# Identity matrix built on GpSimd from one-hot columns, with a new order of the first loads and of the low products

## The chip, the cores and the metric

One Trainium2 chip, the same program on all 8 of its cores, each on 4 of the 32 batch rows. The metric is device microseconds of the slowest core, the median of several runs. The kernel before takes 78.39 us (three runs, 78.21 to 78.42). One execution was taken by the hardware profiler; all rows below are from that one.

## The reference

Everything is float32. Shapes: x is 32 x 256 x 128; 8 heads of 64.

```python
def attn(x, Wqkv, Wo):                       # D = 64, H = 8
    q, k, v = split(einsum('bte,fe->btf', x, Wqkv))   # by head
    q, k = q + pe, k + pe                    # sinusoidal position table
    scores = einsum('bhtd,bhsd->bhts', q, k) / sqrt(D), causal mask
    return einsum('btf,ef->bte', softmax(scores) @ v, Wo)

def ffn(x, w, w1, w2, bias):
    return tanh(x @ w @ w1 @ w2 + bias)

x = x + layernorm(attn(layernorm(x)))
x = x + layernorm(ffn(layernorm(x)))
```

## The kernel before, in words

Each core has 4 batch rows of 256 tokens (two tiles of 128). The work is cut into 16 units: a unit is one pair of heads of one batch row. Each engine has its whole instruction list written out by hand; engines meet only at semaphores, and every engine takes its list strictly in order. So whatever stands behind a waiting instruction on an engine waits too.

The start, which the change touches, goes like this for batch row 0:

- **Loads.** SP's queue issues, in this order: tile 0 of x (L269), weight piece 0 (`load_w`, L267), the position table `pe` (L271), weight pieces 1 and 2, the mask, the x of row 1 (`load_x`, L264), piece 3, then what is needed later. ScalarE's queue issues tile 1 of x (L291) and the 64 KB identity (L292). Pieces 0 and 1 are 128 x 256 floats and hold the query and key columns of pairs 0 and 1; pieces 2 and 3 are twice as wide (pairs 2 and 3; the value columns).
- **First layer norm.** VectorE (DVE) takes mean and variance and adds eps (L623). GpSimd (POOL) raises to the power -0.5 (`make_rstd`, L472). DVE scales tile 0 (L651), ScalarE (ACT) scales tile 1 (L303).
- **Transposition.** TensorE (PE) turns both tiles with the identity as an operand (`turn_x`, L935), having first waited for the identity's load.
- **Splitting.** A float32 product is made as three products of rounded operands: high x high, low x high and high x low. ACT rounds the turned x (`keep_x_hi`, L307), DVE subtracts for the low part (`keep_x_lo`, L667). ACT rounds each weight piece (`round_w`, L298); the low piece `w_lo` is the difference, by DVE for piece 0 (L570) and by POOL for pieces 1 to 3 (L456). The tuple `W_LO_BY` says who makes which.
- **Queries and keys.** `make_qk` does six products per unit: for each of the two halves a high x high (L946) and a low-weight product (L947), then, after a wait for the low x, two products with low x (L951). For row 0 it waits for the low weight piece before the first of them. DVE adds the position table on the way out of PSUM (`keep_qk`, L678).
- **Scores.** `make_scores` (L968), then DVE finds the row maximum (`row_max`, L690), ACT exponentiates (L325), POOL, DVE or ACT scales.

DVE's list begins: the first norm, `take_w_rest(0)`, `keep_x_lo(0)`, `keep_qk(0)`, `stats_x(1)` (L606, needs the x of row 1), `keep_qk(1)`, `take_moments("x", 1)`, `row_max(0)`. POOL's begins: four memsets, `make_rstd("x", 0)`, `take_w_rest(1)`, `take_w_rest(2)`. ACT's begins: `norm_x_first`, `round_w(0)`, `keep_x_hi(0)`, `round_w(1)`, `round_w(2)`, `round_w(3)`, `exps(0)`. PE's begins: 19 warm-up products, `turn_x(0)`, 3 more, `make_qk(0)`, `make_qk(1)`, `make_scores(0)`, `make_qk(2)`, `make_scores(1)`.

Of the kernel before, what the change touches and what calls it, by code (L numbers as in the profile page):

```python
# [7 lines left out]
ALU = mybir.AluOpType  # L8
# [6 lines left out]
P = 128  # L15
# [19 lines left out]
    "dve",  # L35
)
VALS_BY = ("act", "act", "act", "act", "act", "act", "dve", "act")
W_LO_BY = ("dve", "pool", "pool", "pool")
X_HI_BY = ("act", "dve", "act", "dve")
XN_BY = ("none", "pool", "pool", "pool")  # L40
FUSED_BY = ("act", "dve")
# [21 lines left out]
def share(by, i):  # L63

    return by[:i + 1].count(by[i])


def constants(T, D):
    pos = np.arange(T, dtype=np.float32)[:, None]
    div = np.exp(np.arange(0, D, 2, dtype=np.float32) * np.float32(-np.log(10000.0) / D))  # L70
    ang = (pos * div.astype(np.float32)).astype(np.float32)
    pe = np.stack([np.sin(ang), np.cos(ang)], axis=-1).reshape(T, D).astype(np.float32)
    pe_t = np.concatenate([pe.T, pe.T], axis=0)
    causal = np.where(np.arange(P)[None, :] <= np.arange(P)[:, None], 0.0, MASKED).astype(np.float32)
    return np.ascontiguousarray(pe_t), np.ascontiguousarray(causal), np.eye(P, dtype=np.float32)


def build_block(nc, x, w_qkv_t, w_o_t, w_ffn, bias, out, H):
    B, T, E = x.shape
    D = w_o_t.shape[0] // H  # L80
# [8 lines left out]
    SC = T + P  # L89
    assert E == P and TT == 2 and 2 * D == P and PAIRS == 4 and UNITS == len(SCALED_BY)  # L90

    pe_np, mask_np, ident_np = constants(T, D)
    pe_dram = nc.inline_tensor(pe_np, name="pe_table").ap()
    mask_dram = nc.inline_tensor(mask_np, name="causal_mask").ap()
    ident_dram = nc.inline_tensor(ident_np, name="identity").ap()

    x_dram = x.rearrange("b (t p) e -> p b t e", p=P)
    out_dram = out.rearrange("b (t p) e -> p b t e", p=P)
# [1 line left out]
    with ExitStack() as ctx:  # L100
        def sb(name, shape, dt=F32):
            return ctx.enter_context(nc.sbuf_tensor(name, shape, dt))

        def sem(name):
            return ctx.enter_context(nc.semaphore(name))
# [7 lines left out]
        piece_of_pair = [0, 1, 2, 2]  # L113
        w_raw = sb("w_raw", [P, 3 * F])
        w_hi = sb("w_hi", [P, 3 * F], F32R)
        w_lo = sb("w_lo", [P, 3 * F], F32R)
# [5 lines left out]
        bias_rows = sb("bias_rows", [P, E])  # L122
        pe = sb("pe", [P, T])
        mask = sb("mask", [P, 2 * P])
        ident = sb("ident", [P, P])
        warm = sb("warm", [P, 256], BF16)
        half_power, eps, touched = (sb(n, [P, TT]) for n in ("half_power", "eps", "touched"))

        def each(name, shape, dt=F32, n=B):
# [3 lines left out]
        xt_hi, xt_lo = each("xt_hi", [P, T], F32R), each("xt_lo", [P, T], F32R)  # L133
# [10 lines left out]
        x_loaded, stored = [sem(f"x_loaded{b}") for b in range(B)], sem("stored")  # L144
        x_first_loaded = [sem(f"x_first_loaded{t}") for t in range(TT)]
        w_in = [sem(f"w_in{i}") for i in range(len(w_pieces))]
        ident_in, pe_in, mask_in, wo_in, ffn_in, bias_in = (
            sem(n) for n in ("ident_in", "pe_in", "mask_in", "wo_in", "ffn_in", "bias_in"))

        constants_set, warm_set = sem("constants_set"), sem("warm_set")  # L150
        w_hi_made, fused_pe, first_summed, first_mean_made, first_centered = (
            sem(n) for n in ("w_hi_made", "fused_pe", "first_summed", "first_mean_made", "first_centered"))
# [4 lines left out]
        x_turned, x_lo_kept, vals_made = (sem(n) for n in ("x_turned", "x_lo_kept", "vals_made"))  # L157
# [29 lines left out]
        def qk_place(u):  # L187
            return banks[:, QK_BANK[u], :]
# [34 lines left out]
        def qk_columns(p, a):  # L223
            return slice((2 * p + a) * P, (2 * p + a + 1) * P)
# [22 lines left out]
        def columns(t):  # L247
            return slice(t * P, (t + 1) * P)
# [12 lines left out]
        @block.sync  # L261
        def _(sp):
            def load_x(b):
                sp.dma_start(x_in[b][:, :, :], x_dram[:, b, :, :]).then_inc(x_loaded[b], 16)  # L264

            def load_w(i):
                sp.dma_start(w_raw[:, w_pieces[i]], w_qkv_t[:, w_pieces[i]]).then_inc(w_in[i], 16)  # L267

            sp.dma_start(x_in[0][:, 0, :], x_dram[:, 0, 0, :]).then_inc(x_first_loaded[0], 16)  # L269
            load_w(0)  # L270
            sp.dma_start(pe[:, :], pe_dram).then_inc(pe_in, 16)  # L271
            load_w(1)
            load_w(2)
            sp.dma_start(mask[:, P:2 * P], mask_dram).then_inc(mask_in, 16)
            load_x(1)
            load_w(3)
            sp.dma_start(w_ffn_sb[:, :, :], w_ffn).then_inc(ffn_in, 16)
            load_x(2)
            load_x(3)
            sp.dma_start(wo[:, :, :], w_o_t.rearrange("(c f) e -> f c e", f=P)).then_inc(wo_in, 16)  # L280
            sp.dma_start(bias_rows[:, :], bias.unsqueeze(0).to_broadcast([P, E])).then_inc(bias_in, 16)
            for b in range(LAST):
                sp.wait_ge(out_made[OUT_BY[b]], share(OUT_BY, b))
                sp.dma_start(out_dram[:, b, :, :], x2[b][:, :, :]).then_inc(stored, 16)
            sp.wait_ge(tile_out_made, TT)
            sp.dma_start(out_dram[:, LAST, 1, :], x2[LAST][:, 1, :]).then_inc(stored, 16)
            sp.wait_ge(stored, 16 * (LAST + TT))

        @block.scalar
        def _(act):  # L290
            act.dma_start(x_in[0][:, 1, :], x_dram[:, 0, 1, :]).then_inc(x_first_loaded[1], 16)  # L291
            act.dma_start(ident[:, :], ident_dram).then_inc(ident_in, 16)  # L292
            act.wait_ge(constants_set, 2)
            nc.scalar.activation(touched[:, :], eps[:, :], ACT.Exp)

# [151 lines left out]
        def _(pool):  # L447
# [3 lines left out]
            nc.gpsimd.memset(mask[:, 0:P], 0.0).then_inc(mask_in, 16)  # L451
            pool.wait_ge(constants_set, 2)

            def take_w_rest(i):
                pool.wait_ge(w_hi_made, i + 1)
                nc.gpsimd.tensor_tensor(w_lo[:, w_pieces[i]], w_raw[:, w_pieces[i]], w_hi[:, w_pieces[i]].bitcast(F32),  # L456
                                        ALU.subtract).then_inc(w_lo_made["pool"], 1)
# [10 lines left out]
            def make_rstd(name, b, t=None):  # L468
                n, by = norms[name], EPS_BY[name]
                pool.wait_ge(n["eps_added"][by[part(b, t)]], share(by, part(b, t)))  # L470
                one = slice(0, TT) if t is None else slice(t, t + 1)
                nc.gpsimd.tensor_tensor(n["rstd"][:, b, one], n["var_eps"][:, b, one], half_power[:, one], ALU.pow  # L472
                                        ).then_inc(n["rstd_made"], 1)
# [33 lines left out]
            def scale_probs(u):  # L507
# [4 lines left out]
                    ins = nc.gpsimd.tensor_tensor(some, some, inv, ALU.mult)  # L512
                ins.then_inc(scaled["pool"], 1)

            make_rstd("x", 0)
            take_w_rest(1)
            take_w_rest(2)
            add_eps("x", 1)
            make_rstd("x", 1)
# [47 lines left out]
        def _(dve):  # L567
# [97 lines left out]
            def keep_x_lo(b):  # L665
                dve.wait_ge(x_hi_kept[X_HI_BY[b]], share(X_HI_BY, b))
                nc.vector.tensor_tensor(xt_lo[b][:, :], x_turned_place(b), xt_hi[b][:, :].bitcast(F32), ALU.subtract  # L667
                                        ).then_inc(x_lo_kept, 1)
# [5 lines left out]
            def keep_qk(u):  # L674
                if u == 0:
                    dve.wait_ge(pe_in, 16)
                dve.wait_ge(qk_made, u + 1)
                nc.vector.tensor_tensor(qk[u][:, :, :], qk_place(u).rearrange("p (a t) -> p a t", a=2),  # L678
                                        pe[:, :].unsqueeze(1).to_broadcast([P, 2, T]), ALU.add).then_inc(qk_kept, 1)
# [105 lines left out]
            norm_x_first()  # L785
            take_w_rest(0)
            keep_x_lo(0)
            keep_qk(0)
            stats_x(1)
            keep_qk(1)  # L790
# [127 lines left out]
        def _(pe_eng):  # L918
            mm = nc.tensor.matmul
# [5 lines left out]

            def turn_x(b):
                if b == 0:
                    pe_eng.wait_ge(ident_in, 16)
                    pe_eng.wait_ge(x_first_normed_dve, 1)
                else:  # L930
                    pe_eng.wait_ge(xn_made[XN_BY[b]], share(XN_BY, b))
                for t in range(TT):
                    if b == 0 and t == 1:
                        pe_eng.wait_ge(x_first_normed_act, 1)
                    ins = nc.tensor.transpose(x_turned_place(b)[:, columns(t)], xn[b][:, t, :], ident[:, :])  # L935
                ins.then_inc(x_turned, 1)

            def make_qk(u):
                b, p = u // PAIRS, u % PAIRS
                pe_eng.wait_ge(x_hi_kept[X_HI_BY[b]], share(X_HI_BY, b))  # L940
                if b == 0:
                    i = piece_of_pair[p]
                    pe_eng.wait_ge(w_lo_made[W_LO_BY[i]], share(W_LO_BY, i))
                for a in range(2):
                    f, to = qk_columns(p, a), qk_place(u)[:, a * T:(a + 1) * T]
                    mm(to, w_hi[:, f], xt_hi[b][:, :], start=(a == 0), stop=False, skip_group_check=True)  # L946
                    mm(to, w_lo[:, f], xt_hi[b][:, :], start=False, stop=False, skip_group_check=True)  # L947
                pe_eng.wait_ge(x_lo_kept, b + 1)
                for a in range(2):
                    f, to = qk_columns(p, a), qk_place(u)[:, a * T:(a + 1) * T]  # L950
                    ins = mm(to, w_hi[:, f], xt_lo[b][:, :], start=False, stop=True, skip_group_check=True)  # L951
                ins.then_inc(qk_made, 1)

            def make_vals(b, t):
# [280 lines left out]
```

## Time and profile before

| | |
|---|---|
| median of 3 runs | 78.39 us (78.21 to 78.42) |
| the profiled execution, its own time | 78.06 us |
| its span on the slowest core (core 5) | 76.2 us (other cores 75.2 to 76.1) |
| outside that span | 1.86 us |
| busy on the profile's page: PE, DVE, ACT, POOL | 88%, 82%, 71%, 60% of a 75.6 us span |
| DMA traffic | nearly all in the first 11 us |

In a row of the timeline the first number is the start in us from the start of the span, the second is how long it took, then engine, line of the code, operation, what is written and what is read, shapes, and in brackets how long the engine stood idle before it and what ended that. A "q" behind an engine's name is its sequencer, as when it issues a DMA. PEld is the load of the weights of a product, which runs beside PE.

### The profile page before, as it was taken

How to read it: one execution, taken by the hardware profiler on the slowest of the kernel's cores; microseconds unless marked ns; L12 is line 12 of the kernel's file. 1: busy time of each engine (PE TensorE's matmuls, PEld its weight loads, DVE VectorE, ACT ScalarE, POOL GpSimd, SP SyncE). 2: the span in 40 equal slices, each digit the busy share in tenths (PEclk: the TensorE clock that was granted, in tenths of full speed). 3: DMA queues.
4: the chain of work that ended last, by engine and by line, in shares of the span. 5: the costliest groups of instructions: out<-in, count | busy, mean ns of one | idle time of the engine just before them, and what ended most of it. 6: DMA issues, size and time to landing. Idle time of an engine off the chain costs nothing.

```text
span 75.6 us, 2115 instructions; the slowest of 8 cores (75.2 to 76.2 us)
## 1 busy us (share of the span) xinstructions
PE 66.3 (88%) x690; PEld 55.5 (73%) x690; DVE 61.7 (82%) x282; ACT 53.9 (71%) x208; POOL 45.1 (60%) x74
## 2 busy tenths in 40 slices
PE   4968989999999999999999999999999999975000
PEld 3736777788898889988786988998699967953000
DVE  0434899999999999989967959999877899489980
ACT  1634338999999699697938899799969978236100
POOL 3043589884819999810893019139906673759860
PEclk9999999999999999999999999999999999999975
DMA  0949970000000000000000000000000000200213
GB/s 5 204 120 275 288 212 6 4 9 4 0 0 0 0 9 0 0 0 0 13 0 0 0 0 0 13 0 0 0 13 0 0 0 0 69 0 0 69 34 105
DMA packets 4042, 2.75 MB, mean 36 GB/s; under 512 B 320, under 2 KB 3776, under 8 KB 4032
## 3 DMA queue, kind: packets, MB, share of 16 engines
q1 hardware_dynamic: 3600, 2.43, 11.8%
q10 hardware_dynamic: 432, 0.20, 0.9%
q8 instruction: 5, 0.08, 0.4%
q14 instruction: 5, 0.04, 0.2%
HBM read 2.10 MB, written 0.52 MB: 35 GB/s over the span
## 4 chain that ended last, share of the span: by engine, by line
PE 66%; DVE 14%; DMA 7%; ACT 5%; SPq 3%; issue 1%
PE banks L991 15%; PE banks L968 13%; PE banks L979 8%; PE banks L1005 7%; DMA x_in<-in_x 7%; ACT probs L325 4%; PE banks L946 4%; PE banks L947 4%; PE banks L951 4%; DVE banks L690 3%; PE banks L1013 3%; PE banks L961 2%; PE banks L960 2%; PE banks L959 2%; SPq L267 2%; DVE ffn L751 2%
## 5 line engine op out<-in xcount | busy, mean ns | idle before, releaser
L325 ACT ACTIVATE probs<-banks,neg_max 128x256 f32<-128x256 f32 (+1 forms) x64 | 26.2, 437 | 2.0 <-DVE neg_max L690 2.0
L512 POOL TENSOR_TENSOR probs<-probs,inv_sum 128x512 f32<-128x512 f32 (+1 forms) x26 | 20.9, 826 | 6.7 <-DVE inv_sum L696 6.7
L690 DVE CUSTOM_DVE_ANT_0 banks<-banks,mask 128x256 f32<-128x256 f32 (+1 forms) x64 | 20.8, 388 | 1.2 <-PE banks L968 1.1
L968 PE MATMUL banks<-qk 64*128 64x256 f32 (+1 forms) x128 | 14.4, 345 | 0.1
L343 ACT COPY pt<-banks 128x512 f32<-128x512 f32 (+1 forms) x26 | 11.3, 502 | 4.2 <-PE banks L979 4.2
L325 ACT ACTIVATION_READ_ACCUMULATOR probs<-banks,neg_max 128x1 f32 x64 | 14.2, 222 | 0.0
L968 PEld LDWEIGHTS banks<-qk 64*128 64x128 f32 x128 | 11.0, 186 | 2.7 <-issue 0.5
L678 DVE TENSOR_TENSOR qk<-banks,pe 128x512 f32<-128x512 f32 x16 | 10.7, 678 | 1.2 <-PE banks L951 1.1
L991 PE MATMUL banks<-pt,vals 128*64 128x256 f32 (+1 forms) x128 | 11.7, 331 | 0.0
L991 PEld LDWEIGHTS banks<-pt,vals 128*64 128x64 f32 x128 | 8.0, 137 | 2.8
L946 PE MATMUL banks<-xt_hi,w_hi 128*128 128x256 f32 x32 | 8.9, 301 | 0.7 <-POOL w_lo L456 0.5
L690 DVE DVE_READ_ACCUMULATOR2_ANT neg_max<- 128x1 f32 x64 | 9.0, 140 | 0.0
L947 PE MATMUL banks<-xt_hi,w_lo 128*128 128x256 f32 x32 | 8.2, 279 | 0.0
L979 PE MATMUL banks<-ident,probs 64*128 64x64 f32 x192 | 7.9, 223 | 0.0
L979 PEld LDWEIGHTS banks<-ident,probs 64*128 64x128 f32 x192 | 7.2, 138 | 0.5 <-issue 0.4
L946 PEld LDWEIGHTS banks<-xt_hi,w_hi 128*128 128x128 f32 x32 | 6.0, 188 | 1.7 <-issue 0.9
L951 PE MATMUL banks<-xt_lo,w_hi 128*128 128x256 f32 x32 | 6.3, 278 | 0.0
L947 PEld LDWEIGHTS banks<-xt_hi,w_lo 128*128 128x128 f32 x32 | 6.0, 188 | 0.2
L1005 PE MATMUL banks<-wo,heads_t 128*128 128x128 f32 x48 | 6.0, 277 | 0.0
L1005 PEld LDWEIGHTS banks<-wo,heads_t 128*128 128x128 f32 x48 | 5.6, 192 | 0.2 <-issue 0.2
L472 POOL TENSOR_TENSOR x_rstd<-x_var_eps,half_power 128x2 f32<-128x2 f32 x4 | 2.9, 722 | 4.7 <-DVE x_var_eps L623 4.5
L924 PE MATMUL banks<-warm 128*128 128x256 bf16 x22 | 4.5, 385 | 1.0 <-POOL warm L448 1.0
(90 smaller groups left out, 118.7 us busy)
## 6 DMA issues: line engine op xcount, KB each, us to landing
w_raw<-in_w_qkv_t SPq DMA_DIRECT2D x2, 256.0 KB, 5.2
x_in<-in_x SPq DMA_DIRECT2D x3, 128.0 KB, 5.3
out_x<-x SPq DMA_DIRECT2D x3, 128.0 KB, 1.8
w_raw<-in_w_qkv_t SPq DMA_DIRECT2D x2, 128.0 KB, 4.2
wo<-in_w_o_t SPq DMA_DIRECT2D x1, 256.0 KB, 6.0
w_ffn_sb<-in_w_ffn SPq DMA_DIRECT2D x1, 192.0 KB, 5.3
pe<-pe_table SPq DMA_DIRECT2D x1, 128.0 KB, 4.3
x_in<-in_x SPq DMA_DIRECT2D x1, 64.0 KB, 2.1
```

Source lines behind the costliest of these rows:

```text
L325: ins = nc.scalar.activation(some[:, h, lo:hi], scores_place(u, h)[:, lo:hi], ACT.Exp, bias=neg_max[:, u, i:i + 1], scale=-1.0, accum_out= ...
L343: ins = nc.scalar.copy(to, source)
L512: ins = nc.gpsimd.tensor_tensor(some, some, inv, ALU.mult)
L678: nc.vector.tensor_tensor(qk[u][:, :, :], qk_place(u).rearrange("p (a t) -> p a t", a=2), pe[:, :].unsqueeze(1).to_broadcast([P, 2, T]), A ...
L690: ins = nc.vector.tensor_tensor_reduce(some, some, mask[:, t * P:2 * P], -SCALE, HIGHEST, ALU.add, ALU.min, neg_max[:, u, i:i + 1])
L946: mm(to, w_hi[:, f], xt_hi[b][:, :], start=(a == 0), stop=False, skip_group_check=True)
L947: mm(to, w_lo[:, f], xt_hi[b][:, :], start=False, stop=False, skip_group_check=True)
L951: ins = mm(to, w_hi[:, f], xt_lo[b][:, :], start=False, stop=True, skip_group_check=True)
L968: ins = mm(scores_place(u, h)[:, at:at + keys], qk[u][r, 0, q_lo:q_lo + P], qk[u][r, 1, 0:keys], start=(at == 0), stop=True, skip_group_ch ...
L979: ins = nc.tensor.transpose(turned_place(u, f)[:, n * D:(n + 1) * D], some[r, h, lo:lo + P], ident[r, r])
L991: ins = mm(to[h * D:(h + 1) * D, :], vals[b][:, s, f:f + D], rhs[slot][:, h, :], start=(s == 0), stop=(s == 1))
L1005: ins = mm(attn_place(b, t), heads_t[b][:, p, columns(t)], wo[:, p, :], start=(p == 0), stop=(p == PAIRS - 1))
```

## The change

Four edits:

1. The 64 KB identity is no longer loaded. A 12 KB table of one-hot columns (24 floats in each of the 128 partitions: 8 columns for p // 16, 16 for p % 16) takes its place as second load in ACT's queue. POOL multiplies the two parts, broadcast against each other, into the 128 x 128 identity (`make_ident`). This is POOL's first piece of work behind the memsets, ahead of `make_rstd("x", 0)`, and it waits for the table's load. `turn_x(0)` waits for POOL's semaphore in place of the load's.
2. In SP's queue weight piece 1 goes ahead of the position table.
3. The low part of weight piece 1 is made by DVE, behind `keep_x_lo(0)` and ahead of `keep_qk(0)`, no longer by POOL.
4. `make_qk` does both high x high products, then both with low x, then both with the low weight; the wait for the low weight piece stands ahead of the last two only, and the wait for the rounded weight piece ahead of the first. This holds for all 16 units (the waits for weights for row 0 alone).

```diff
-W_LO_BY = ("dve", "pool", "pool", "pool")
+W_LO_BY = ("dve", "dve", "pool", "pool")
...
+    one_hots = np.concatenate([p // 16 == np.arange(8)[None, :], p % 16 == np.arange(16)[None, :]], axis=1).astype(np.float32)
...
             load_w(0)
+            load_w(1)
             sp.dma_start(pe[:, :], pe_dram).then_inc(pe_in, 16)
-            load_w(1)
             load_w(2)
...
-            act.dma_start(ident[:, :], ident_dram).then_inc(ident_in, 16)
+            act.dma_start(one_hots[:, :], one_hots_dram).then_inc(one_hots_in, 16)
...
+            def make_ident():
+
+                pool.wait_ge(one_hots_in, 16)
+                nc.gpsimd.tensor_tensor(ident[:, :].rearrange("p (i j) -> p i j", j=16), one_hots[:, 0:8].unsqueeze(2).to_broadcast([P, 8, 16]),
+                                        one_hots[:, 8:24].unsqueeze(1).to_broadcast([P, 8, 16]), ALU.mult).then_inc(ident_made, 1)
...
+            make_ident()
             make_rstd("x", 0)
-            take_w_rest(1)
             take_w_rest(2)
...
             keep_x_lo(0)
+            take_w_rest(1)
             keep_qk(0)
...
                 if b == 0:
-                    pe_eng.wait_ge(ident_in, 16)
+                    pe_eng.wait_ge(ident_made, 1)
                     pe_eng.wait_ge(x_first_normed_dve, 1)
...
                 if b == 0:
-                    i = piece_of_pair[p]
+                    pe_eng.wait_ge(w_hi_made, i + 1)
+                for a in range(2):
+                    f, to = qk_columns(p, a), qk_place(u)[:, a * T:(a + 1) * T]
+                    mm(to, w_hi[:, f], xt_hi[b][:, :], start=(a == 0), stop=False, skip_group_check=True)
+                pe_eng.wait_ge(x_lo_kept, b + 1)
+                for a in range(2):
+                    f, to = qk_columns(p, a), qk_place(u)[:, a * T:(a + 1) * T]
+                    mm(to, w_hi[:, f], xt_lo[b][:, :], start=False, stop=False, skip_group_check=True)
+                if b == 0:
                     pe_eng.wait_ge(w_lo_made[W_LO_BY[i]], share(W_LO_BY, i))
                 for a in range(2):
                     f, to = qk_columns(p, a), qk_place(u)[:, a * T:(a + 1) * T]
-                    mm(to, w_hi[:, f], xt_hi[b][:, :], start=(a == 0), stop=False, skip_group_check=True)
-                    mm(to, w_lo[:, f], xt_hi[b][:, :], start=False, stop=False, skip_group_check=True)
-                pe_eng.wait_ge(x_lo_kept, b + 1)
-                for a in range(2):
-                    f, to = qk_columns(p, a), qk_place(u)[:, a * T:(a + 1) * T]
-                    ins = mm(to, w_hi[:, f], xt_lo[b][:, :], start=False, stop=True, skip_group_check=True)
+                    ins = mm(to, w_lo[:, f], xt_hi[b][:, :], start=False, stop=True, skip_group_check=True)
```

## Rows read from the trace of the kernel before

**Rows 1.** Cores: span and mean granted clock, four of the eight.
```profile
core 2: 75.2 us, clock 0.966
core 3: 75.7 us, clock 0.979
...
core 5: 76.2 us, clock 0.964
core 6: 76.1 us, clock 0.977
```
**Rows 2.** The chain that ended last, core 5: start us, us, what; its early part.
```profile
2.11 4.99 DMA w_raw<-in_w_qkv_t
7.12 0.41 ACT w_hi L298
...
7.60 0.74 POOL w_lo L456
...
9.46 0.69 DVE qk L678
...
10.43 0.43 DVE banks L690
```
**Rows 3.** Timeline: the first row maximum of cores 2, 3 and 6, in turn.
```profile
9.48 0.41 DVE L690 CUSTOM_DVE_ANT_0 banks<-banks,mask 128x256 f32<-128x256 f32 x1
...
9.88 0.41 DVE L690 CUSTOM_DVE_ANT_0 banks<-banks,mask 128x256 f32<-128x256 f32 x1
...
10.37 0.43 DVE L690 CUSTOM_DVE_ANT_0 banks<-banks,mask 128x256 f32<-128x256 f32 x1
```
**Rows 4.** Timeline of core 5, from the identity's issue to the first queries and keys.
```profile
1.18 0.45 ACTq L292 DMA_DIRECT2D ident<-identity  x1
...
3.93 0.80 POOL L472 TENSOR_TENSOR x_rstd<-x_var_eps,half_power 128x2 f32<-128x2 f32 x1 [2.77 <-DVE x_var_eps L623]
...
4.84 0.29 DVE L651 TENSOR_SCALAR xn<-xn,x_rstd 128x128 f32<-128x128 f32 x1 [0.68 <-POOL x_rstd L472]
...
5.28 0.66 PE L935 MATMUL banks<-ident,xn 128*128 128x128 f32 x2
...
5.56 0.42 DVE L570 TENSOR_TENSOR w_lo<-w_raw,w_hi 128x256 fp32r<-128x256 f32 x1 [0.43 <-ACT w_hi L298]
```
**Rows 5.** Timeline of core 6, from the first transposition to the first scores.
```profile
5.68 0.41 ACT L298 CAST w_hi<-w_raw 128x256 fp32r<-128x256 f32 x1 [0.46 <-DMA w_raw<-in_w_qkv_t]
5.90 0.44 PE L935 MATMUL banks<-ident,xn 128*128 128x128 f32 x2 [1.06 <-DMA ident<-identity]
...
6.38 0.37 ACT L307 CAST xt_hi<-banks 128x256 fp32r<-128x256 f32 x1 [0.29 <-PE banks L935]
...
6.78 0.42 DVE L667 TENSOR_TENSOR xt_lo<-banks,xt_hi 128x256 fp32r<-128x256 f32 x1 [0.24 <-ACT xt_hi L307]
...
7.38 0.39 PE L951 MATMUL banks<-xt_lo,w_hi 128*128 128x256 f32 x2
...
7.88 0.69 DVE L678 TENSOR_TENSOR qk<-banks,pe 128x512 f32<-128x512 f32 x1 [0.68 <-PE banks L951]
...
9.29 0.93 PE L968 MATMUL banks<-qk 64*128 64x256 f32 x8
```
**Rows 6.** DMA issues of core 6, us to landing; last, core 5's identity.
```profile
pe<-pe_table SPq DMA_DIRECT2D x1, 128.0 KB, 4.4
...
x_in<-in_x ACTq DMA_DIRECT2D x1, 64.0 KB, 2.3
ident<-identity ACTq DMA_DIRECT2D x1, 64.0 KB, 4.7
...
ident<-identity ACTq DMA_DIRECT2D x1, 64.0 KB, 3.9
```
**Rows 7.** Windows of core 6: stretch, engines' busy us, granted clock, DMA share, GB/s.
```profile
3.50:4.00 0.50, 0.50 (x5) 0.33 (x3) 0.47 (x4) 0.00 (x0) 0.08 (x1) 1.00 0.06 18
4.00:4.50 0.50, 0.50 (x5) 0.39 (x4) 0.15 (x1) 0.00 (x0) 0.50 (x1) 1.00 0.07 25
4.50:5.00 0.50, 0.34 (x4) 0.06 (x1) 0.17 (x1) 0.18 (x1) 0.22 (x1) 1.00 0.79 236
5.00:5.50 0.50, 0.00 (x0) 0.00 (x0) 0.12 (x1) 0.22 (x1) 0.00 (x0) 1.00 1.06 305
```
**Rows 8.** DMA queues of core 6, stretch 4.0 to 5.5: ACT's queue, packets, MB, share.
```profile
q10 hardware_dynamic: 77, 0.03, 8.0%
```
**Rows 9.** POOL's groups by form, core 5, 0 to 20 us: count, busy us, mean ns.
```profile
L478 POOL TENSOR_TENSOR xn<-x_in,x_moments 128x256 f32<-128x256 f32 x2 | 1.2, 612 | 0.1
...
L466 POOL TENSOR_TENSOR x_var_eps<-x_moments,eps 128x2 f32<-128x2 f32 x2 | 0.4, 196 | 1.7 <-DVE x_moments L613 1.7
```
**Rows 10.** Timeline of core 3, DVE from the statistics of row 1's x.
```profile
8.74 0.49 DVE L606 BATCH_NORM_STATS2 x_stats<-x_in 128x6 f32<-128x128 f32 x2 [0.27 <-DMA x_in<-in_x]
```

More of the change, by code:

```diff
@@ L74, in constants @@
     causal = np.where(np.arange(P)[None, :] <= np.arange(P)[:, None], 0.0, MASKED).astype(np.float32)
-    return np.ascontiguousarray(pe_t), np.ascontiguousarray(causal), np.eye(P, dtype=np.float32)
+    p = np.arange(P)[:, None]
+    one_hots = np.concatenate([p // 16 == np.arange(8)[None, :], p % 16 == np.arange(16)[None, :]], axis=1).astype(np.float32)
+    return np.ascontiguousarray(pe_t), np.ascontiguousarray(causal), np.ascontiguousarray(one_hots)
 def build_block(nc, x, w_qkv_t, w_o_t, w_ffn, bias, out, H):
@@ L90, in build_block @@
     assert E == P and TT == 2 and 2 * D == P and PAIRS == 4 and UNITS == len(SCALED_BY)
-    pe_np, mask_np, ident_np = constants(T, D)
+    pe_np, mask_np, one_hots_np = constants(T, D)
     pe_dram = nc.inline_tensor(pe_np, name="pe_table").ap()
     mask_dram = nc.inline_tensor(mask_np, name="causal_mask").ap()
-    ident_dram = nc.inline_tensor(ident_np, name="identity").ap()
+    one_hots_dram = nc.inline_tensor(one_hots_np, name="identity_factors").ap()
     x_dram = x.rearrange("b (t p) e -> p b t e", p=P)
@@ L124, in build_block @@
         mask = sb("mask", [P, 2 * P])
-        ident = sb("ident", [P, P])
+        ident, one_hots = sb("ident", [P, P]), sb("one_hots", [P, 24])
         warm = sb("warm", [P, 256], BF16)
@@ L146, in build_block @@
         w_in = [sem(f"w_in{i}") for i in range(len(w_pieces))]
-        ident_in, pe_in, mask_in, wo_in, ffn_in, bias_in = (
-            sem(n) for n in ("ident_in", "pe_in", "mask_in", "wo_in", "ffn_in", "bias_in"))
+        ident_made = sem("ident_made")
+        one_hots_in, pe_in, mask_in, wo_in, ffn_in, bias_in = (
+            sem(n) for n in ("one_hots_in", "pe_in", "mask_in", "wo_in", "ffn_in", "bias_in"))
         constants_set, warm_set = sem("constants_set"), sem("warm_set")
@@ L939, in make_qk @@
                 b, p = u // PAIRS, u % PAIRS
+                i = piece_of_pair[p]
                 pe_eng.wait_ge(x_hi_kept[X_HI_BY[b]], share(X_HI_BY, b))
                 if b == 0:
-                    i = piece_of_pair[p]
+                    pe_eng.wait_ge(w_hi_made, i + 1)
[7 more added lines that the diff above has]
+                if b == 0:
                     pe_eng.wait_ge(w_lo_made[W_LO_BY[i]], share(W_LO_BY, i))
```

## The prediction, made before the changed kernel ran

> **What bounds the kernel now.** I read the table of cores first, then the chain that ended last, then the timeline of the first 11 us on several cores, then the DMA views.
>
> The cores end at 75.2 to 76.2 us [rows 1]. On core 5, the slowest, the chain of waits starts with the load of weight piece 1, which lands at 7.1 us; ACT rounds it (0.41), POOL subtracts (0.74), PE makes the second queries and keys, DVE moves them out at 9.46, and the first row maximum starts at 10.43 [rows 2]. Behind that the chain is PE nearly throughout. The question is whether a shift of this start reaches the end. The cores answer it: span less start of the first row maximum is 65.7 on core 2 (75.2 - 9.48), 65.8 on core 3 (75.7 - 9.88), 65.8 on core 5 (76.2 - 10.43), 65.7 on core 6 (76.1 - 10.37) [rows 1 to 3]. The starts differ by 0.95 us and the rest is the same to 0.1 us. So the end is the first row maximum plus 65.75, and the change is worth what it does to that instruction on the core where it is latest. That core's 76.2 us goes with an execution of 78.06 us, 1.86 outside the span; the median of the three runs is 78.39, 0.33 above. I work out shifts and add them to 78.39.
>
> **The change, part by part.** 0.3% of this kernel, about what a measurement can tell, is 0.24 us.
>
> *Weight piece 1 ahead of the position table, its low part by DVE, low products last.* These three go together. Piece 1 takes the table's place, issued 0.46 us sooner and with 128 KB less ahead of it; on core 6 the table landed 4.4 us after its issue at 1.65, at 6.05 [rows 6]. Piece 1 needs ACT after `keep_x_hi(0)`, then 0.42 of DVE in place of POOL's 0.74 [rows 2, 4]. The DVE time is hidden: before `keep_qk(0)` DVE stood idle for 0.68 us waiting for PE [rows 5]. If piece 1 came late, that cover is gone: `take_w_rest(1)` stands ahead of `keep_qk(0)` on DVE, which would wait with it. The position table, in turn, takes piece 1's place and lands by 7.1; `keep_qk(0)` needs it at 7.5 to 7.9 today, and later than that in my forecast, so this costs nothing. Within `make_qk(0)` the low-x products now stand two products earlier and wait for `keep_x_lo(0)`, which ends 0.42 after its start; in the rows the low-x pair starts 0.60 after it (7.38 against 6.78) [rows 5]. The six products thus end about 0.1 later than today. For rows 1 to 3 of the batch PE's list already waits for the low x ahead of `make_qk`, so I take nothing there.
>
> With piece 1 no longer last, the start hangs on x alone. From core 6's rows, counted from the start of the first transposition, T: rounding of x 0.48 later, low x 0.40 after that, `keep_qk(0)` 1.10 after that (5.90, 6.38, 6.78, 7.88), plus the 0.1 just found. Then 0.69 for `keep_qk(0)` and 0.06 to the first scores, and 1.08 from the scores to the row maximum (9.29 to 10.37) [rows 3, 5]. Sum: T + 3.91. `make_qk(1)` fits in between. With today's T of 5.28 to 5.90 this alone gives row maxima of 9.2 to 9.8.
>
> *The identity by POOL.* This edit decides. POOL is idle until the variance arrives; its `make_rstd` runs 3.93 to 4.73, DVE's scaling starts at 4.84, and the transposition can start 0.42 later [rows 4]. `make_ident` now stands in front of `make_rstd` and waits for a load, so everything behind it on POOL waits for that load, and with it ACT's `norm_x_first`, behind which `round_w(0)` stands, and the whole x path. Its own time has no row; between 0.20 for two columns and 0.61 for 256 [rows 9] I take 0.40 for 128. If the one-hot table lands at L, then T = L + 0.05 + 0.40 + 0.80 + 0.11 + 0.42 = L + 1.78, whenever that is later than today's T. So the row maximum starts at L + 5.69, and today's 10.43 is kept only for L up to 4.74.
>
> What is L? The table takes the identity's place: second in ACT's queue, issued at 1.18. The first load of that queue took 2.3 us, which would give L = 3.5; the identity took 3.9 on core 5 and 4.7 on core 6, landing at 5.1 to 5.9 [rows 4, 6]. The reason is not its size. From 3.5 to 4.5 us core 6 moved 18 to 25 GB/s, against 236 to 305 afterwards [rows 7], and 77 packets of ACT's queue, more than half of the identity's, came only in the stretch from 4.0 to 5.5 [rows 8]. The weights were held up likewise: piece 0 is first rounded at 5.68, after a wait for it [rows 5]. The new table has as many rows for the engines to move, 128, in the same place in line; it is shorter, and 52 KB fewer go by, but a row that stands behind a held-up weight row waits like the identity's. Bounds: 3.5 and 5.9. I take 5.4 for the worst core, nearer to the identity's rows than to those of x: 4.2 after the issue, in the lower half of the identity's 3.9 to 4.7, since the short rows drain faster after the pause.
>
> *Sum.* L = 5.4 gives T = 7.18 and a first row maximum at 11.09, 0.66 later than 10.43: 78.06 + 0.66 = 78.72 in the profiled execution, 79.05 from the median. I say **79.0**. Its own range: L from 4.95 to 5.9 gives +0.2 to +1.15, so 78.6 to 79.6. Taken away at no cost: PE's wait for the identity (up to 1.06 us [rows 5]) and POOL's 0.74, which lie in the shadow of the longer wait. PE stands idle for about 2 us between its warm-up and T; rows show half a us without any product at a full granted clock [rows 7] and nothing longer, so I charge nothing and let the upper end hold it.
>
> **The rivals.**
>
> *The one-hot table is early on every core* (faster). Then `make_ident` ends before the variance arrives, if L is at most 3.45, and costs little up to 4.0; T is 5.25 everywhere and T + 3.91 is 9.2. What is late next: weight piece 0 on core 6, whose rounding at 5.68 holds up `keep_x_hi(0)` to 6.05, for a row maximum at 6.05 + 3.43 = 9.5 [rows 5]; and the x of row 1 on core 3, awaited until 8.74, with 1.14 from there to the row maximum at 9.88, a little less with fewer bytes [rows 3, 10]. The worst core starts at 9.5 to 9.9, on average 0.7 below 10.43: 77.7. It decides from L below 4.0 on all eight cores. For it: x took 2.3 on that queue. Against it: the identity took 3.9 or more on every core, and one late row on one core is enough to lose it.
>
> By the Trainium skill, "DMA: Bandwidth & Descriptors", "Anatomy of one DMA", a transfer costs a fixed part of about 2.0 us and then its bytes over 436 GB/s; as an estimate from that page the table would land at 3.2, and this rival would hold. The load of x agrees with that rule (2.3), the identity's rows do not (3.9 and 4.7 for the same 64 KB).
>
> *The gains and the wait cancel* (within 0.3%). If the last table rows come right as the pause ends, L is 4.5 to 4.95, the row maximum 10.2 to 10.6, and the time 78.2 to 78.6: 78.4.
>
> *The change does not do what it says: piece 1 is not earlier*, since the pause falls on it. It lands at 7.1 as today, is rounded by 7.5 and subtracted by 8.0, and the row maximum comes at about 9.7, still before what the x path gives. So this rival moves nothing by itself; it would only take some of the gain from the first.
>
> **How the numbers follow.** Late table: 0.58, early table: 0.32, cancelled: 0.10. These are also the chances of slower, faster and same. The pause stands in the rows of cores 5 and 6 alike by their identity's landing, hence the first number; that a 12 KB load might slip through before it, hence the second. Cases of both signs hold most of the chance, so the range is wide: it reaches from the early case with its bounds (row maximum at 9.5 on the worst core, -0.9, 77.5) to L = 5.9 (+1.15, 79.55, so 79.6).
>
> **What would show it.** Right: a POOL row of `make_ident` after a wait for the one-hot load at 4.9 to 5.9 us on at least one core, `make_rstd` behind it at 5.4 or later, the transposition at about 7, piece 1 rounded right behind x, the first row maximum near 11, and 65.75 from there to the end. Wrong: the one-hot load landing near 3.5 on all cores, `make_rstd` at 3.9 as today, and the row maximum at 9.5 to 9.9. If the span no longer follows the first row maximum by 65.75, the shift was taken up or added to further on, and the step on the cores fails.

## The result, and the profile after

The changed kernel takes 80.79 us (median of four runs, 79.89 to 89.22) against 78.31 us of the kernel before, run beside it (78.21 to 78.42). The ratio is 1.0294, with an interval of 1.0239 to 1.0349. Some runs are disturbed and slower, like the one at 89.22: here and below the ratios leave them out, the medians do not. The profiled execution took 80.83 us, 2.77 more than that of before.

The table of cores (span, mean granted clock) is the first view to read. Before, the eight cores lay within 1.0 us [rows 1]; now they spread over 3.6.

```profile
core 0: 75.4 us, clock 0.962
core 1: 77.8 us, clock 0.962
core 2: 76.9 us, clock 0.981
core 3: 78.7 us, clock 0.973
...
core 6: 79.0 us, clock 0.970
```

The chain that ended last on core 6 (start us, us, what), its early part:

```profile
1.18 4.34 DMA one_hots<-identity_factors
...
5.67 0.40 POOL ident L460
6.07 0.68 POOL x_rstd L481
...
6.85 0.30 DVE xn L660
...
7.29 0.66 PE banks L945 x2
...
11.37 1.61 PE banks L982 x8
...
13.11 0.43 DVE banks L699
```

Before, this chain began with weight piece 1 and ran through POOL's low piece to a first row maximum at 10.43 [rows 2]. Now it begins with the 12 KB table, which lands at 5.52 (1.18 + 4.34). Everything that follows on POOL, DVE and PE comes in the order that the forecast wrote down, up to the transposition at 7.29. The first row maximum then starts at 13.11, and the span ends 65.9 us later (79.0 - 13.1), as on every other core (65.9 to 66.0; before 65.7 to 65.9).

The table's landing differs from core to core. Three rows of DMA issues (KB, us from issue to landing): ACT's two first loads on core 6, then the table on core 0.

```profile
x_in<-in_x ACTq DMA_DIRECT2D x1, 64.0 KB, 2.5
...
one_hots<-identity_factors ACTq DMA_DIRECT2D x1, 12.0 KB, 4.3
...
one_hots<-identity_factors ACTq DMA_DIRECT2D x1, 12.0 KB, 2.5
```

Over the eight cores it is 2.5, 4.1, 4.0, 4.0, 2.9, 2.8, 4.3 and 3.2. Cores 0, 4 and 5 have it before 4.2 us, and there the span is 75.4 to 75.9.

The late landing is only part of the loss. The next two views are timelines (start, us, engine, line, operands, idle time before) of two cores with nearly the same transposition, first core 6, then core 2:

```profile
5.67 0.40 POOL L460 TENSOR_TENSOR ident<-one_hots 128x128 f32<-128x128 f32 x1 [4.51 <-DMA one_hots<-identity_factors]
...
7.29 0.66 PE L945 MATMUL banks<-ident,xn 128*128 128x128 f32 x2 [2.05 <-DVE xn L660]
...
7.74 0.85 PE L934 MATMUL banks<-warm 128*128 128x256 bf16 x3
...
11.30 1.65 PE L982 MATMUL banks<-qk 64*128 64x256 f32 x8
```

```profile
6.99 0.41 PE L945 MATMUL banks<-ident,xn 128*128 128x128 f32 x2 [1.75 <-DVE xn L660]
7.23 0.49 PE L934 MATMUL banks<-warm 128*128 128x256 bf16 x3
...
9.90 0.93 PE L982 MATMUL banks<-qk 64*128 64x256 f32 x8 [0.15 <-DVE qk L687]
...
10.99 0.43 DVE L699 CUSTOM_DVE_ANT_0 banks<-banks,mask 128x256 f32<-128x256 f32 x1
```

Core 2 starts its transposition 0.30 earlier and its row maximum 2.12 earlier. On core 6 each group of products takes longer: 0.66 against 0.41, 0.85 against 0.49, 1.65 against 0.93. From the transposition to the row maximum core 2 needs 4.00, core 6 5.82.

The windows of core 1 (stretch, busy us of PE, PEld, DVE, ACT and POOL, granted clock, DMA share, GB/s) say what that is:

```profile
6.00:7.00 1.00, 0.00 (x0) 0.00 (x0) 0.29 (x1) 0.39 (x2) 0.51 (x1) 1.00 0.94 234
7.00:8.00 1.00, 0.95 (x5) 0.73 (x5) 0.43 (x1) 0.56 (x3) 0.00 (x0) 0.52 0.89 271
8.00:9.00 1.00, 1.00 (x5) 0.82 (x4) 0.76 (x2) 0.95 (x3) 0.00 (x0) 0.50 0.93 311
...
11.00:12.00 1.00, 1.00 (x10) 0.83 (x10) 0.90 (x5) 0.00 (x0) 0.12 (x1) 1.00 0.07 21
```

On that core PE did nothing from 4.51 (the end of its warm-up) to 7.05, and then the granted clock is 0.50, the lower of its two levels (1.2 GHz). The three warm-up products behind the transposition take 0.85 on this core too, at 7.51. From 11 to 12 the clock is back at 1.00 (2.4 GHz).

Core 6 came to the same durations another way. The trace's first record of a full clock stands at 3.63 on core 1, at 5.77 on core 2 and only at 12.91 on core 6 (over the eight cores 3.6 to 13.1). So core 1's clock had risen and fell after the pause, while core 6's had not risen when the pause began. The warm-up agrees; core 6, then core 1:

```profile
1.00 4.24 PE L934 MATMUL banks<-warm 128*128 128x256 bf16 x19 [1.00 <-POOL warm L451]
...
1.00 3.51 PE L934 MATMUL banks<-warm 128*128 128x256 bf16 x19 [1.00 <-POOL warm L451]
```

The same 19 products take 4.24 without a rise and 3.51 with one on the way. Core 2 also took 4.24; its clock rose inside its pause.

### The profile page after: what moved, and what is told of

It reads as the page before. It is cut to its first block, busy times and chain, and to the rows that moved or that the text cites. A ratio compares the mean times of both kernels' runs of the same rounds, so it can differ in the third digit from the quotient of the medians.

```text
span 79.0 us, 2116 instructions; the slowest of 8 cores (75.4 to 79.0 us)
## 1 busy us (share of the span) xinstructions
PE 68.7 (87%) x690; PEld 57.6 (73%) x690; DVE 62.2 (79%) x283; ACT 53.7 (68%) x208; POOL 44.8 (57%) x74
## 4 chain that ended last, share of the span: by engine, by line
PE 77%; DVE 10%; DMA 5%; issue 2%; POOL 1%; ACTq 1%; ACT 0%; DVEq 0%; POOLq 0%
PE banks L982 16%; PE banks L1005 14%; PE banks L993 8%; PE banks L1019 7%; PE banks L956 5%; DMA one_hots<-identity_factors 5%; PE banks L960 5%; PE banks L965 5%; PE banks L973 3%; PE banks L1027 3%; PE banks L974 2%; PE banks L975 2%; PE banks L945 2%; DVE ffn L760 1%; DVE banks L699 1%
## 5 line engine op out<-in xcount | busy, mean ns | idle before, releaser
L982 PE MATMUL banks<-qk 64*128 64x256 f32 (+1 forms) x128 | 15.1, 359 | 0.4 <-DVE qk L687 0.4
L982 PEld LDWEIGHTS banks<-qk 64*128 64x128 f32 x128 | 11.5, 195 | 3.2 <-issue 0.7
L956 PE MATMUL banks<-xt_hi,w_hi 128*128 128x256 f32 x32 | 7.5, 320 | 0.0
L960 PE MATMUL banks<-xt_lo,w_hi 128*128 128x256 f32 x32 | 6.9, 298 | 0.0
L965 PE MATMUL banks<-xt_hi,w_lo 128*128 128x256 f32 x32 | 6.8, 296 | 0.0
L934 PE MATMUL banks<-warm 128*128 128x256 bf16 x22 | 5.1, 420 | 1.0 <-POOL warm L451 1.0
L965 PEld LDWEIGHTS banks<-xt_hi,w_lo 128*128 128x128 f32 x32 | 5.4, 206 | 0.0
L960 PEld LDWEIGHTS banks<-xt_lo,w_hi 128*128 128x128 f32 x32 | 5.3, 205 | 0.0
```

The source lines that it names most:

```text
L960: mm(to, w_hi[:, f], xt_lo[b][:, :], start=False, stop=False, skip_group_check=True)
L965: ins = mm(to, w_lo[:, f], xt_hi[b][:, :], start=False, stop=True, skip_group_check=True)
L982: ins = mm(scores_place(u, h)[:, at:at + keys], qk[u][r, 0, q_lo:q_lo + P], qk[u][r, 1, 0:keys], start=(at == 0), stop=True, skip_group_ch ...
```

## The experiments

My theory after the result had two parts: `make_ident` in front of `make_rstd` makes the first norm wait for a load, and TensorE, idle behind that wait, does its next products at 1.2 GHz. The rival was that edits 2 to 4 (load order, low piece by DVE, low products last) cost something themselves. T stands below for the start of the first transposition.

### The wait moved out of the way

```diff
-            make_ident()
             make_rstd("x", 0)
+            make_ident()
```

> The changed kernel with one line moved: POOL makes the reciprocal deviation of row 0 first, the identity behind it. Theory A (the late one-hot table, landing at 4.0 to 5.6 us, holds up the whole x path on POOL, and the long idle time of TensorE that follows keeps its clock at 1.2 GHz for longer): the deviation is back at 3.9 to 4.7 us on every core, the identity is made between 5.1 and 6.1, the first transposition starts at 5.5 to 6.2 in place of 5.5 to 7.3, the first row maximum at 9.5 to 10.4 in place of 9.5 to 13.1, and the time falls from 80.8 to 77.8 to 78.4 us. Rival theory B (edits 2 to 4, the new order of loads, of DVE's work and of the products, are what costs): the transposition is early, yet the time stays above 80.

Measured: 78.77 us (77.69 to 79.0, ten runs), ratio 0.9995 [0.9938, 1.0053]; the profiled execution 77.73. Its timeline on core 6:

```profile
3.80 0.80 POOL L481 TENSOR_TENSOR x_rstd<-x_var_eps,half_power 128x2 f32<-128x2 f32 x1 [2.65 <-DVE x_var_eps L632]
...
5.55 0.40 POOL L460 TENSOR_TENSOR ident<-one_hots 128x128 f32<-128x128 f32 x1 [0.95 <-DMA one_hots<-identity_factors]
...
6.01 0.44 PE L945 MATMUL banks<-ident,xn 128*128 128x128 f32 x2 [0.78 <-POOL ident L460]
```

The table lands as late as in the changed kernel (4.3 us after its issue on core 6 in both), but only the transposition waits for it: T is 5.2 to 6.0, and on core 6 it is 6.01 in place of 7.29. The 1.3 us between them are the work that was queued behind the wait. PE now pauses 0.78 us there, not 2.05, and its products run at a full clock (0.44). The runs fall into two sets, 77.7 to 77.9 and 78.8 to 79.0; in the upper one a core ends at 77.0 to 77.2. The expectation named 77.8 to 78.4, so the upper set, and with it the median, lies above it. No execution of that set was profiled, so what sets it apart stays open. Both sets are below the rival's 80.

### Edits 2 to 4 without the new identity

```diff
-            act.dma_start(one_hots[:, :], one_hots_dram).then_inc(one_hots_in, 16)
+            act.dma_start(ident[:, :], ident_dram).then_inc(ident_in, 16)
...
-            make_ident()
             make_rstd("x", 0)
```

> The changed kernel with its first edit undone: the identity is loaded as in the kernel before, edits 2 to 4 stay. Theory A: the transposition starts at 5.3 to 5.9 us as before the change, weight piece 1 no longer ends last, the first row maximum of the worst core is at 9.6 to 9.9, and the time is 77.4 to 77.8 us, 0.5 to 0.9 below the kernel before. Rival theory B: 80 us or more.

Measured: 77.93 us, ratio 0.9987 [0.9946, 1.0028]. Edits 2 to 4 show no cost, so the rival theory falls, but they bring no measurable gain either; the 77.4 to 77.8 expected was missed by 0.1. Why not stands in DVE's timeline on core 5, the core with the latest row maximum:

```profile
8.88 0.49 DVE L605 BATCH_NORM_STATS2 x_stats<-x_in 128x6 f32<-128x128 f32 x2 [0.76 <-DMA x_in<-in_x]
9.28 0.68 DVE L677 TENSOR_TENSOR qk<-banks,pe 128x512 f32<-128x512 f32 x1
...
10.03 0.41 DVE L689 CUSTOM_DVE_ANT_0 banks<-banks,mask 128x256 f32<-128x256 f32 x1
```

T there is 5.25, so T + 3.91 would give 9.16. But `stats_x(1)`, ahead of `keep_qk(1)` and `row_max(0)` on DVE, stands 0.76 us for the x of row 1, and the row maximum comes 1.15 behind its start. Over the cores it is 9.66 to 10.03, before 9.48 to 10.43.

### The new identity alone

The kernel before with the one-hot table, `make_ident` ahead of `make_rstd("x", 0)`, and PE waiting for it; loads and low products as before.

```diff
-            act.dma_start(ident[:, :], ident_dram).then_inc(ident_in, 16)
+            act.dma_start(one_hots[:, :], one_hots_dram).then_inc(one_hots_in, 16)
...
+            make_ident()
             make_rstd("x", 0)
```

> The kernel before with the first edit alone: the identity from one-hot columns, made by POOL ahead of the reciprocal deviation; old order of loads and products, low piece 1 by POOL. Theory A: the one-hot table lands at 4.0 to 5.6 us, the transposition of the worst core starts near 7.3, POOL's low piece 1 comes behind that, the clock rises late on the late cores, and the time is 80.5 to 81.5 us, as slow as the whole change or up to 0.7 slower. Rival theory B: near 78.3.

Measured: 80.68 us, ratio 1.0317 [1.024, 1.0394]. The whole loss is there with this edit alone. Core 7 of it reads as core 6 above: `make_ident` at 5.63, T at 7.25, the eight score products in 1.65, the row maximum at 13.04.

### The clock kept up

```diff
-            warm_up(19, 3)
+            warm_up(34, 3)
```

> The changed kernel with 34 products in TensorE's first warm-up in place of 19, so that TensorE is kept at work for longer while the x path waits. The wait for the one-hot table is untouched. Theory A with the clock: from the first transposition to the first row maximum takes 3.9 to 4.3 us on every core, in place of up to 5.8; the worst core's row maximum moves from 13.1 to about 11.5, and the time falls by 1.2 to 1.8 to 79.0 to 79.6 us. Theory A without the clock (the wait alone costs all 2.5 us): the time stays at 80.3 to 81.

Measured: 79.36 us, ratio 1.0172 [1.0077, 1.0267]. The load is as late as in the changed kernel (`make_ident` at 3.7 to 6.1), and yet T to the row maximum is 3.98 to 4.01 on every core. The first record of a full clock stands at 3.8 to 6.2, ahead of T on all of them. Timeline of core 4:

```profile
7.20 0.38 PE L945 MATMUL banks<-ident,xn 128*128 128x128 f32 x2
7.42 0.49 PE L934 MATMUL banks<-warm 128*128 128x256 bf16 x3
...
10.10 0.92 PE L982 MATMUL banks<-qk 64*128 64x256 f32 x8
...
11.19 0.43 DVE L699 CUSTOM_DVE_ANT_0 banks<-banks,mask 128x256 f32<-128x256 f32 x1
```

So about 1.4 us of the loss of 2.5 (80.8 to 79.4) go with the clock. The rest is not the wait alone. On cores 1, 3, 4 and 5 PE comes from the longer warm-up without a pause, and the warm-up itself holds T up: on core 4 x is normalized by 6.34 and T is 7.20. On core 6, the last to end, it is the wait: its table landed 4.8 us after the issue (4.3 in the changed kernel), T is 7.76 and the row maximum 11.76.

### The clock let down, with no wait added

The counterpart, on the kernel before: fewer warm-up products, nothing else.

```diff
-            warm_up(19, 3)
+            warm_up(9, 3)
```

> The kernel before the change with 9 warm-up products in place of 19: nothing waits longer, TensorE only stands idle from about 3.0 us on instead of from 4.2. If idle time of TensorE ahead of the transposition is what keeps its clock down, the transposition stays at 5.3 to 5.9, the first full-clock record comes later than 7 us on several cores, T to first row maximum is 5.0 to 5.8 there, spans 76.5 to 77.8 and the time 78.9 to 80.1. If the clock has no part in it, T to row maximum stays at 4.1 to 5.2 as before and the time at 78.0 to 78.5.

Measured: 79.82 us (79.17 to 80.81), ratio 1.0165 [1.0111, 1.0219]. T is 5.2 to 5.7 (before 5.3 to 5.9), while T to the row maximum grows from 4.1 to 5.2 before to 4.7 to 5.8. The first record of a full clock stands at 8.4 to 11.8, before at 4.1 to 6.6. Timeline of core 5:

```profile
1.00 2.10 PE L924 MATMUL banks<-warm 128*128 128x256 bf16 x9 [1.00 <-POOL warm L448]
5.73 0.69 PE L935 MATMUL banks<-ident,xn 128*128 128x128 f32 x2 [2.64 <-DMA ident<-identity]
...
9.74 1.65 PE L968 MATMUL banks<-qk 64*128 64x256 f32 x8
...
11.55 0.43 DVE L690 CUSTOM_DVE_ANT_0 banks<-banks,mask 128x256 f32<-128x256 f32 x1 [0.86 <-PE banks L968]
```

PE idles from 3.1 to 5.73, and the score products take 1.65 once more. Together with the longer warm-up, this shows the second part of the theory: a late T with PE kept busy longer costs no clock, an idle PE without a later T does.

### The table first in the queue

```diff
+            act.dma_start(one_hots[:, :], one_hots_dram).then_inc(one_hots_in, 16)
             act.dma_start(x_in[0][:, 1, :], x_dram[:, 0, 1, :]).then_inc(x_first_loaded[1], 16)
-            act.dma_start(one_hots[:, :], one_hots_dram).then_inc(one_hots_in, 16)
```

> The changed kernel with the one-hot table as the first load in ScalarE's queue, ahead of the second tile of row 0's x; POOL's order stays. If the spread of its landing (2.5 to 4.3 us after issue) comes from its place behind the x tile, it lands at 2.9 to 3.4 us of the span on all cores, make_ident starts by 3.4, the transposition at 5.2 to 5.9 and the time is 77.5 to 78.2. If the spread comes from the burst of loads that all queues and cores issue at the start, it lands at up to 5.0 on some cores all the same, make_ident there at 4.8 to 5.1, transposition at 6.5 to 6.8, first row maximum at 10.5 to 12.5, and the time is 78.6 to 80.3.

Measured: 81.15 us, ratio 1.0419 [1.0356, 1.0481]: slower still. The DMA issues of its core 6:

```profile
x_in<-in_x ACTq DMA_DIRECT2D x1, 64.0 KB, 4.7
...
one_hots<-identity_factors ACTq DMA_DIRECT2D x1, 12.0 KB, 1.9
```

The table now lands 1.9 to 2.3 us after its issue on all eight cores; in its place it is the second tile of x that takes 3.1 to 4.7. So the landing goes by the place in line. The time missed the expected 77.5 to 78.2. I priced the table's landing right and forgot whose place it took: the first norm needs that tile, and `make_rstd` starts at 5.1 to 6.7. The same core 6 gives the cleanest windows of the clock (columns as above):

```profile
8.00:9.00 1.00, 1.00 (x5) 0.63 (x5) 0.42 (x1) 0.55 (x3) 0.00 (x0) 0.50 1.11 306
...
11.00:12.00 1.00, 1.00 (x7) 0.78 (x6) 0.93 (x3) 0.00 (x0) 0.18 (x1) 0.50 0.09 27
```

Here T to the row maximum is 5.82 and the scores take 1.65, the durations of core 6 in the changed kernel, under a granted clock of 0.50 throughout.

### The identity without any load

POOL makes it from nothing: a fill with zeros, then a selection that sets the diagonal. Edits 2 to 4 stay.

```diff
-            act.dma_start(one_hots[:, :], one_hots_dram).then_inc(one_hots_in, 16)
...
-                pool.wait_ge(one_hots_in, 16)
-                nc.gpsimd.tensor_tensor(ident[:, :].rearrange(...), ..., ALU.mult).then_inc(ident_made, 1)
+                nc.gpsimd.memset(ident[:, :], 0.0).then_inc(ident_zeroed, 1)
+                pool.wait_ge(ident_zeroed, 1)
+                nc.gpsimd.affine_select(out=ident[:, :], in_=ident[:, :], compare_op=ALU.not_equal, fill=1.0, base=0,
+                                        pattern=[[-1, P]], channel_multiplier=1).then_inc(ident_made, 1)
```

> The changed kernel with edits 2 to 4, but the identity made by POOL with no load at all: POOL fills 128x128 with zeros and sets the diagonal, ahead of make_rstd, while it would stand idle. If the loss of the change is the wait for the small load and TensorE's clock behind it, make_rstd starts at 3.4 to 4.0 on every core, the first transposition at 5.1 to 5.8, the first row maximum at 9.6 to 10.1 (held there by stats_x(1), which waits for row 1's x until 8.5 to 8.9), T to row maximum under 4.8, spans 75.4 to 76.0, time 77.5 to 78.1. If edits 2 to 4 or an identity made on POOL cost something of their own, 78.6 or more with every load landed in time. If row 1's x lands earlier with one load less, first row maximum at 9.2 to 9.5 and 77.0 to 77.4.

Measured: 77.64 us, ratio 0.9977 [0.9946, 1.0007]. Timeline of core 2:

```profile
1.09 0.20 POOL L458 MEMSET ident<- 128x128 f32 x1
...
1.53 0.29 POOL L460 TENSOR_SCALAR_AFFINE_SELECT ident<-ident 128x128 f32<-128x128 f32 x1 [0.24 <-POOL ident L458]
...
4.96 0.41 PE L945 MATMUL banks<-ident,xn 128*128 128x128 f32 x2 [0.17 <-DVE xn L660]
...
8.58 0.49 DVE L615 BATCH_NORM_STATS2 x_stats<-x_in 128x6 f32<-128x128 f32 x2 [0.74 <-DMA x_in<-in_x]
...
9.72 0.41 DVE L699 CUSTOM_DVE_ANT_0 banks<-banks,mask 128x256 f32<-128x256 f32 x1
```

The identity is ready at 1.8 us on every core, T is 5.0 to 5.5, no core is left behind (spans 75.1 to 75.7), and it is 3.2 us faster than the changed kernel (80.79, run in another series; the ratios are 0.9977 and 1.0294). Against the kernel before, the interval still holds 1. On core 2 the next limit is again the x of row 1. Core 0, whose row maximum is the latest (9.76), does not wait for it: its T is 5.51, and its clock is full only from 6.11.

### Row 1's statistics out of the way, and row 1's x earlier

On top of the identity without a load, first DVE's order, then the load's queue:

```diff
-            stats_x(1)
             keep_qk(1)
-            take_moments("x", 1)
             row_max(0)
+            stats_x(1)
+            take_moments("x", 1)
```

> As e5 (no load for the identity), and on DVE stats_x(1) and take_moments of row 1 moved behind row_max(0). If the gain of edits 2 to 4 is held back by DVE standing at stats_x(1) for row 1's x, the first row maximum starts at 9.1 to 9.5, T to row maximum is 3.9 to 4.2 on every core, and with the rigid 65.9 us behind it the time is 77.0 to 77.4. If row 1's moments are then late for what follows (norm of row 1 on POOL), the distance from the row maximum to the end grows above 66.2 and the time stays at 77.6 or more. If the row maximum was not held by stats_x(1), it stays at 9.6 to 10.1.

Measured: 80.16 us (78.86 to 80.34), without a ratio; the lowest run is 1.2 us above the median of the kernel it was built on. On core 0 of the profiled execution the granted clock fell again at 13.8, so I read the other seven. There the first row maximum starts at 8.9 to 9.5, as in the first case of the expectation, but 67.4 to 67.8 us lie behind it where there were 65.9: on core 1 the chain goes from the late `stats_x(1)` through POOL's variance, power and the low part of weight piece 3, which stands behind them in POOL's list. So the time follows its second case.

```diff
             act.dma_start(x_in[0][:, 1, :], x_dram[:, 0, 1, :]).then_inc(x_first_loaded[1], 16)
+            act.dma_start(x_in[1][:, :, :], x_dram[:, 1, :, :]).then_inc(x_loaded[1], 16)
...
-            load_x(1)
             load_w(3)
```

> As e5 (identity made by POOL without a load, edits 2 to 4), and row 1's x loaded by ScalarE's queue, in the second place that the one-hot table had, rather than seventh by SP's. If what is left of the gain of edits 2 to 4 is held by stats_x(1) waiting for that load (until 8.1 to 8.6 in e5), stats_x(1) starts right behind keep_qk(0) at 7.7 to 8.6, T to first row maximum is 3.9 to 4.2 on every core, the first row maximum at 9.0 to 9.6 and the time is 77.0 to 77.5. If the early 128 KB take the way of the second tile of row 0's x or of the weights, make_rstd starts later than 4.4 or w_hi later than 5.6 and the time is 77.7 or more. If the row maximum was not held by that load, it stays at 9.5 to 9.8 and 77.5 to 77.8.

Measured: 78.21 us (77.38 to 80.85), ratio 0.9963 [0.9928, 0.9997]. T to the row maximum is now 4.0 to 4.3 on every core, where it was 4.2 to 4.8, so that load was what held the slowest of these. The 77.0 to 77.5 expected for that case did not come: on four cores (2, 4, 6 and 7) 66.4 to 67.0 us lie behind the row maximum, and the end gives the gain back. The chain of core 7:

```profile
2.59 6.31 DMA w_raw<-in_w_qkv_t
...
8.92 0.63 ACT w_hi L300
...
9.61 1.29 POOL w_lo L465
...
10.94 0.50 PE banks L965 x2
```

Weight piece 2 lands at 8.9, 6.31 after its issue (in the kernel without a load, piece 2 is first rounded at 6.8 to 7.7 on all cores), and the third queries and keys wait for it, with the second scores behind them in PE's list. The 128 KB only changed places in the line.

The same with three warm-up products more, and then the kernel before with them and nothing else:

```diff
-            warm_up(19, 3)
+            warm_up(22, 3)
```

> As e9 with 22 warm-up products in place of 19. If the clock of some cores rises late in some executions of e9, those get rarer and the median falls by up to 0.3 us: 76.9 to 77.4. If e9 has its full clock before the transposition already, the same time as e9 within 0.2 us; if the three products more stand in the way of the transposition, T at 5.4 or later and up to 0.4 us more.

Measured: 78.05 us, ratio 0.9992 [0.9954, 1.0029]: no gain over the run without them, as in the second case of the expectation.

> The kernel before the change with 22 warm-up products in place of 19 and nothing else, beside e8 with 9. If before the change TensorE's clock rises in time in most executions and the first row maximum is set by the low piece on POOL and the load of the identity, the time stays within 0.3 us of before (77.7 to 78.5). If a late clock costs the kernel before something too, it falls to 77.3 to 77.7.

Measured: 77.98 us, ratio 0.9966 [0.9939, 0.9993], inside the first case of its expectation. No version found here is faster than the kernel before by more than 0.4%.

## Why the prediction was wrong

The direction was right, the size was not: 2.5 us in the medians against 0.6, outside the range. By its own steps:

- **The end follows the first row maximum.** Right: 65.9 to 66.0 behind it on all cores, against the 65.75 used.
- **The landing L and the path to T.** Right. 5.4 was taken for the worst core and 5.52 measured; `make_ident` took the 0.40 assumed; T = L + 1.78 gives 7.30, measured 7.29. That the agreement is this close is partly luck: two gaps were off by about 0.1 each and cancel (0.15 from landing to `make_ident`, 0.05 assumed; 1.62 from there to T, 1.73 assumed), and in the run with the longer warm-up core 6 had L = 6.0, above the bound of 5.9.
- **T + 3.91.** Right at a full clock: 4.00 on cores 0 and 2. Core 2, with T at 6.99, has its row maximum at 10.99, 0.1 from the 11.09 forecast.
- **"rows show half a us without any product at a full granted clock [rows 7] and nothing longer, so I charge nothing and let the upper end hold it".** This step failed: the pause of PE was priced at nothing. The runs show it as a term of 1.8 us on cores 3 and 6 (5.82 - 4.00) and of about 0.9 and 1.0 on cores 1 and 7 (4.85 and 5.04). With it the forecast's 11.09 becomes 12.9, against 13.11, and its 79.05 us become 80.9, against 80.79. The upper end of 79.6 was made from L = 5.9 alone, so it did not hold the term either.
- **How the row misled.** It was true of its own core: core 6 of the kernel before has its first record of a full clock at 4.31, ahead of the pause, and its two transpositions behind the pause, 1.06 us in all, take 0.44 [rows 5]. It did not hold for a pause of 2 us, nor for cores whose clock had not yet risen. Such a core stood in the rows of before: on core 5 the transpositions take 0.66 [rows 4], and its first record of a full clock comes at 5.95. The duration of equal products tells the two apart. The column alone does not, ahead of a core's first record: in the changed kernel it shows 1.00 for core 6 from 11 to 12 us, with the first record at 12.91, while the eight scores take 1.65, which is what they take at 0.50 in the run with the table first.
- **The gain of edits 2 to 4.** Row maxima of 9.2 to 9.8 were expected from them alone; 9.66 to 10.03 came. The limit was named, with its price of 1.14 behind the wait for row 1's x [rows 10], but only in the rival of the early table, not in the sum.
- **The rival of the early table** fell on five of eight cores (landing 4.4 to 5.5) and came near on three (3.7 to 4.1). It also gave a gain for an early identity, 77.7; the identity without a load has 77.64 against 77.94 beside it, a gain of 0.3 that is not told from none.

The page that spoke for that rival, the Trainium skill, "DMA: Bandwidth & Descriptors", "Anatomy of one DMA", fits its rule to the path of loads that GpSimd issues, which the forecast passed over. By that fit 12 KB would take 2.03 us, an estimate for ACT's loads here. It agrees with the table first in ACT's queue (1.9 to 2.3); second in line, 2.5 to 4.3 were measured, and the measurement decides.

The Trainium skill, "TensorE: Matmul & The Clock Gate", "What's actually happening", puts the penalty of the clock's ramp below 1% of a typical span. Here 1.8 of 78 us is 2.3%, because the slow products stand on the only path at the start; the measurement decides. The same section of the Trainium skill says that the same kernel shows different counts of slow products from run to run; cores 2 and 6 differ likewise within one execution.

## What to carry to other kernels

A wait put at the head of an in-order list is charged to everything queued behind it: the same late load put the transposition off by 1.3 us more ahead of `make_rstd` than behind it. When a change lengthens an engine's idle time ahead of the critical products, price TensorE's clock as a term of its own, and read it from the durations of equal products on every core, not from one core's column, which may have no record yet. Before counting a gain, look one wait further: here the x of row 1 stood right behind the wait that was removed, and each load moved forward put another one back.

## What the runs showed of the hardware

- A load's landing at the start went by its place in the queue far more than by its size. First in ACT's queue 12 KB took 1.9 to 2.3 us and 64 KB 2.1 to 3.0; second in it 12 KB took 2.4 to 4.8 and 64 KB 2.5 to 4.7 (all cores of the profiled runs). What makes the second one wait is not shown.
- Nearly the same pause of PE did not give an equal clock. Cores 2 and 6 both stood idle ahead of T (1.75 and 2.05 us) after equal warm-ups; one had its full clock from 5.77, the other did its next 25 products slowly. Which of the two a core gets stays open.
- The clock can fall behind a pause when PE is at work again: on core 1 of the run with the table first PE paused for 1.65 us up to T at 6.48, did its first products at a full clock (0.41 and 0.49), and the granted clock fell to 0.50 at 7.70.
- POOL made a 128 x 128 identity from nothing in 0.20 and 0.29 us, together a little more than the 0.40 to 0.48 of the product of one-hot columns, but without waiting for a load.
